# First attention of a transformer block: token parts kept twice, the next chunk prepared in other slots, residual taken out by bank, SBUF-only steps moved to GpSimd

**Profiler page.** The page is one execution under the profiler, slowest core; times in us unless marked ns, Lnnn a source line. Parts: engine busy times, 40 slices in busy tenths (PEclk is TensorE's granted clock), DMA queues, the critical chain, the costliest instruction groups (busy, mean ns, idle before and its releaser), DMA issues. The chain is left out here.

```text
span 2307.7 us, 48690 instructions
## 1 busy us (share of the span) xinstructions
PE 2015.2 (87%) x13983; PEld 1747.0 (76%) x13983; DVE 1665.1 (72%) x4189; ACT 1456.9 (63%) x3617; POOL 868.8 (38%) x1569
## 2 busy tenths in 40 slices
PE   2899898988988998479999998899999968599997
PEld 1677777777777777358898897788889867488775
DVE  3567777767777676578888886688888857444658
ACT  2667676766767665348878886588888843245442
POOL 1343434334343432015454442254545433540505
PEclk7989999999999999689999999999999975899999
DMA  3100000000010000710000000000000011243625
GB/s 123 29 15 15 25 14 24 23 19 19 19 33 14 14 15 10 264 38 1 0 0 0 0 0 0 1 0 0 0 0 0 0 65 66 83 163 111 197 92 163
DMA packets 66377, 95.42 MB, mean 41 GB/s; under 512 B 7472, under 2 KB 56496, under 8 KB 66096
## 3 DMA queue, kind: packets, MB, share of 16 engines
q1 hardware_dynamic: 60080, 76.97, 10.3%
q0 software_dynamic: 6144, 16.79, 2.3%
HBM read 51.00 MB, written 38.54 MB: 39 GB/s over the span
## 5 line engine op out<-in xcount | busy, mean ns | idle before, releaser
L398 POOL TENSOR_SCALAR wa_prob<-wa_prob,wa_rinv 128x192 f32<-128x192 f32 x512 | 242.1, 487 | 521.7 <-DVE wa_rinv L567 521.6
L1098 ACT CAST la_pThi<-la_b_t 128x512 fp32r<-128x512 f32 x512 | 292.7, 588 | 141.9 <-PE la_b_t L1414 134.0
L1169 DVE TENSOR_TENSOR la_pTlo<-la_b_t,la_pThi 128x512 fp32r<-128x512 f32 x520 | 346.4, 683 | 43.3 <-ACT la_pThi L1098 40.5
L1037 POOL TENSOR_SCALAR la_prob<-la_prob,la_rinv,la_level 128x1024 f32<-128x1024 f32 x256 | 305.2, 1202 | 78.5 <-DVE la_rinv L1280 78.5
L1271 DVE TENSOR_REDUCE la_nmax<-la_b_s 128x1 f32<-128x1024 f32 x256 | 310.9, 1215 | 24.1 <-PE la_b_s L1403 24.1
L1414 PE MATMUL la_b_t<-la_ident,la_prob 128*128 128x128 f32 x2048 | 303.4, 277 | 11.5 <-DVE la_pTlo L1169 5.0
L1111 ACT ACTIVATE la_prob<-la_b_s,la_nmax 128x1024 f32<-128x1024 f32 x256 | 288.3, 1126 | 7.1 <-DVE la_nmax L1271 4.9
L1414 PEld LDWEIGHTS la_b_t<-la_ident,la_prob 128*128 128x128 f32 x2048 | 235.7, 141 | 62.8 <-DVE la_pTlo L1169 35.9
L1423 PE MATMUL la_b_o<-la_pThi,la_v_st 128*128 128x256 f32 x1024 | 268.9, 296 | 0.0
L1423 PE MATMUL la_b_o<-la_pTlo,la_v_st 128*128 128x256 f32 x1024 | 253.4, 281 | 0.0
L1403 PE MATMUL la_b_s<-la_khi,la_q_now 128*128 128x512 f32 x512 | 221.1, 432 | 14.0 <-ACT la_prob L1111 14.0
(11 more groups left out here) (318 smaller groups left out, 5360.1 us busy)
## 6 DMA issues: line engine op xcount, KB each, us to landing
x_sorted<-la_zeros SPq DMA_DIRECT2D x10, 1024.0 KB
ex_arena<-x_sorted SPq DMA_DIRECT2D x80, 128.0 KB, 2.3
y_sorted<-ex_arena SPq DMA_DIRECT2D x80, 128.0 KB, 1.7
ex_arena<-in_experts SPq DMA_DIRECT2D x9, 768.0 KB, 4.0
wa_xa<-in_x SPq DMA_DIRECT2D x8, 512.0 KB, 5.2
wa_v_st<-wa_v_st SPq DMA_DIRECT2D x16, 256.0 KB
wa_xr<-in_x SPq DMA_DIRECT2D x8, 512.0 KB, 3.9
x_scratch<-wa_xr SPq DMA_DIRECT2D x8, 512.0 KB, 2.7
```

The source lines that it names most:

```text
L398: x = nc.gpsimd.tensor_scalar(p, p, rinv[:, r, hd:hd + 1], 1.0, ALU.mult, ALU.mult)
L1037: nc.gpsimd.tensor_scalar(p, p, rinv[:, h:h + 1], level[:, h, j:j + 1], ALU.mult, ALU.mult).then_inc(S["pn"], 1)
L1098: nc.scalar.copy(pT[0][:, 4 * j:4 * j + 4, h % 2, :], b_t[j % 2][:].rearrange("p (k n) -> p k n", k=4)).then_inc(S["thi"], 1)
L1169: return nc.vector.tensor_tensor(out, psum, hi.bitcast(F32), ALU.subtract)
```

**Starting point.**

| | before |
|---|---|
| time, median of 3 runs | 2310.14 us |
| the profiled execution: its own time | 2309.46 us |
| its span in the trace | 2307.7 us |
| TensorE busy | 2015.2 us (87%) |
| VectorE busy | 1665.1 us (72%) |
| ScalarE busy | 1456.9 us (63%) |
| GpSimd busy | 868.8 us (38%) |
| projections of the first attention in the trace, first to last | 65.0 to 886.5 us |

**Task.**

```python
h = _layernorm(x, axis=-1) * (1 + ca) + sa
...
q = (x @ Wq).reshape(B, S, H, Dh)      # H = 16, Dh = 64; k and v alike
...
scores = jnp.einsum('bihd,bjhd->bhij', q, k) * scale
allowed = (j <= i) & (j >= i - W)      # W = 64
scores = jnp.where(allowed[None, None, :, :], scores, jnp.finfo(scores.dtype).min)
attn = jax.nn.softmax(scores, axis=-1)
out = jnp.einsum('bhij,bjhd->bihd', attn, v).reshape(B, S, H * Dh)
return out @ Wo
...
x = x + ga * _L0_attn_ref(h, ...)      # ca, sa, ga: rows made from the condition c
h = _layernorm(x, axis=-1) * (1 + cb) + sb
x = x + gb * _L0_ffn_ref(h, ...)       # latent attention and a mixture of 8 experts, not touched
```

**Modification.**

- `hT`, the transposed modulated tokens in high and low part, is kept twice, and chunks alternate between the two homes; the loop over chunks is unrolled by two, so the mask array shrinks from four entries to two.
- In slot 7 both `h_transposes` and the splitting that follows are placed earlier, in another order of banks.
- `o_sum` is added in place of partitions: `half` gets 128 partitions and each half of a head pair stays in the partitions of its output.
- The residual is in two parts: `gate` on VectorE reads PSUM, `add_residual` on GpSimd adds in SBUF. The next `out_proj` waits for `gate` of the bank's two tiles only.
- The subtraction `o_lo`, the layer norm's normalising and `add_residual` run on GpSimd.
- The first value of the inverse root is a power of -0.5 on GpSimd, where before a square root on ScalarE and a reciprocal on VectorE made it. Moments, variances, roots and modulation stand one or more slots earlier or are spread over slots 3 to 6.

```diff
+        minus_half = sb("minus_half", [P, CT], F32)
...
-        hT = [sb(f"hT{s}", [P, KD, CH], F32R) for s in ("hi", "lo")]
+        hT = [[sb(f"hT{i}{s}", [P, KD, CH], F32R) for s in ("hi", "lo")] for i in range(2)]
...
-        half = sb("half", [DH, 2, CH], F32)
+        half = sb("half", [P, CH], F32)
...
         USES = []
-        for w in range(SLOTS):
+        for w in range(SLOTS - 1):
             USES += [("klo", w), ("qlo", w)] + [("vlo", n) for n in VALUES[w]]
-        USES += [("hlo", k) for k in range(KD)]
+        USES += [("klo", SLOTS - 1), ("hlo", 0), ("qlo", SLOTS - 1), ("hlo", 1)]
...
-                slot(counts(eng, 0), counts(eng, 1), 0, w, lambda i: i >= 0, True)
-            with eng.Fori(1, NG - 1) as g:
-                for w in range(SLOTS):
-                    slot(counts(eng, g), counts(eng, g + 1), g, w, lambda i: True, True)
+                slot(counts(eng, 0), counts(eng, 1), 0, 0, w, lambda i: i >= 0, True)
+            with eng.Fori(0, (NG - 2) // 2) as n:
+                for par, g in ((1, 2 * n + 1), (0, 2 * n + 2)):
+                    for w in range(SLOTS):
+                        slot(counts(eng, g), counts(eng, g + 1), g, par, w, lambda i: True, True)
             for w in range(SLOTS):
-                slot(counts(eng, NG - 1), None, NG - 1, w, lambda i: True, False)
+                slot(counts(eng, NG - 1), None, NG - 1, 1, w, lambda i: True, False)
             for w in range(4):
-                slot(counts(eng, NG), None, NG, w, lambda i: i < 0, False)
+                slot(counts(eng, NG), None, NG, 0, w, lambda i: i < 0, False)
...
+            nc.gpsimd.memset(minus_half[:], -0.5).then_inc(S["init"], 1)
...
+            def root(need):
+                need("var", 1, apart=True)
+                nc.gpsimd.tensor_tensor(rstd[:], var[:], minus_half[:], ALU.pow).then_inc(S["rs"], 1)
 
             def modulate(nxt, m, t):
+                if t == 0:
+                    nxt("nwt", 3, apart=True)
+                nc.gpsimd.tensor_scalar(xa[:, t, :], xa[:, t, :], mv[:, t, 0:1], rstd[:, t:t + 1],
+                                        ALU.subtract, ALU.mult).then_inc(S["xn"], 1)
                 nxt("xn", t + 1, apart=True)
...
+            def o_lo(need, i):
+                need("ohi", i + 1, apart=True)
+                nc.gpsimd.tensor_tensor(oT[1][:], o_sum[:], oT[0][:].bitcast(F32), ALU.subtract).then_inc(S["olo"], 1)
+
+            def add_residual(need, t):
+                need("xr", 0)
+                need("res1", t + 1 - CT, apart=True)
+                nc.gpsimd.tensor_tensor(xr[:, t, :], xr[:, t, :], gated[:, t % 2, :], ALU.add).then_inc(S["res2"], 1)
...
+                root(need)
                 for t in range(CT):
                     modulate(need, 0, t)
 
-            def slot(need, nxt, g, w, live, more):
+            def slot(need, nxt, g, par, w, live, more):
+                if live(w - 4):
+                    o_lo(need, w - 4)
                 if live(w - 1):
                     normalise(need, w - 1, 0)
                 if live(w):
                     halo_in(need, w)
                 if live(w - 1):
                     normalise(need, w - 1, 1)
+                if w == 4 and live(-1):
+                    add_residual(need, 2)
+                    add_residual(need, 3)
+                if live(w - 1):
                     normalise(need, w - 1, 2)
                     normalise(need, w - 1, 3)
                 if live(w):
                     halo_out(need, w)
-                if more and w in (5, 6):
-                    modulate(nxt, g + 1, 2 * (w - 5))
-                    modulate(nxt, g + 1, 2 * (w - 5) + 1)
+                if w == 3 and live(-1):
+                    add_residual(need, 0)
+                    add_residual(need, 1)
+                if more and 3 <= w < 3 + CT:
+                    modulate(nxt, g + 1, w - 3)
+                if more and w == 1:
+                    root(nxt)
             pool.wait_ge(S["init"], INIT)
             chunks(pool, begin, slot)
+            for t in range(2, CT):
+                add_residual(counts(pool, NG), t)
...
-                nc.scalar.copy(half[:, hd, :], b_o[DH:P, :]).then_inc(S["oc"], 1)
+                nc.scalar.copy(half[DH * hd:DH * hd + DH, :], b_o[DH * (1 - hd):DH * (1 - hd) + DH, :]).then_inc(S["oc"], 1)
...
-            def root(need):
-                need("var", 1)
-                nc.scalar.activation(rstd[:], var[:], ACT.Sqrt).then_inc(S["sd"], 1)
-
-            def h_hi(need, k):
+            def h_hi(need, par, k):
                 need("hT", k + 1)
-                nc.scalar.copy(hT[0][:, k, :], x_bank("hlo", k)[:]).then_inc(S["hhi"], 1)
+                nc.scalar.copy(hT[par][0][:, k, :], x_bank("hlo", k)[:]).then_inc(S["hhi"], 1)
 
             def begin(need, g):
-                root(need)
                 act.wait_ge(S["init"], INIT)
                 for k in range(KD):
-                    h_hi(need, k)
-
-            def slot(need, nxt, g, w, live, more):
+                    h_hi(need, 0, k)
+
+            def slot(need, nxt, g, par, w, live, more):
                 if live(w):
                     k_hi(need, w)
+                if more and w == SLOTS - 1:
+                    h_hi(nxt, 1 - par, 0)
                 if live(w - 2):
                     t_hi(need, w - 2, 0)
                 if live(w - 3):
...
                     t_hi(need, w - 2, 1)
                 if live(w - 1):
                     exp(need, w - 1, 1)
+                if more and w == SLOTS - 1:
+                    h_hi(nxt, 1 - par, 1)
                 if live(w - 2):
                     t_hi(need, w - 2, 2)
                 if live(w):
                     for n in VALUES[w][:1]:
                         v_hi(need, n)
-                if more and w == SLOTS - 1:
-                    h_hi(nxt, 0)
                 if live(w - 1):
                     exp(need, w - 1, 2)
-                if more and w == SLOTS - 1:
-                    h_hi(nxt, 1)
                 if live(w - 2):
                     t_hi(need, w - 2, 3)
                 if live(w - 3):
...
                         v_hi(need, n)
                 if live(w - 3):
                     o_hi(need, w - 3)
-                if more and w == 2:
-                    root(nxt)
             chunks(act, begin, slot)
...
-                nc.vector.tensor_tensor(o_sum[DH * hd:DH * hd + DH, :], b_o[0:DH, :], half[:, hd, :], ALU.add).then_inc(S["oa"], 1)
-
-            def o_lo(need, i):
-                need("ohi", i + 1)
-                lo(oT[1][:], o_sum[:], oT[0][:], "olo")
+                rows = slice(DH * hd, DH * hd + DH)
+                nc.vector.tensor_tensor(o_sum[rows, :], b_o[rows, :], half[rows, :], ALU.add).then_inc(S["oa"], 1)
 
             def moments(need):
                 need("x", 16)
...
                 nc.vector.tensor_scalar(var[:], mv[:, :, 1], EPS_LN, None, ALU.add).then_inc(S["var"], 1)
 
             def inverse_roots(need):
-                need("sd", 1)
-                nc.vector.reciprocal(rstd[:], rstd[:]).then_inc(S["rs"], 1)
                 need("rs", 1)
                 newton_rsqrt(nc, dve, rstd[:], var[:], newton[:], lambda k: need("nwt", k), S["nwt"])
 
-            def normalise(need):
-                for t in range(CT):
-                    nc.vector.tensor_scalar(xa[:, t, :], xa[:, t, :], mv[:, t, 0:1], rstd[:, t:t + 1],
-                                            ALU.subtract, ALU.mult).then_inc(S["xn"], 1)
-
-            def h_lo(need, k):
+            def h_lo(need, par, k):
                 need("hhi", k + 1)
-                lo(hT[1][:, k, :], x_bank("hlo", k)[:], hT[0][:, k, :], "hlo")
-
-            def first_mask(need, g):
+                lo(hT[par][1][:, k, :], x_bank("hlo", k)[:], hT[par][0][:, k, :], "hlo")
+
+            def first_mask(need, g, par):
                 need("ttr", 0)
-                nc.vector.tensor_copy(mask0[:], mask[:, bass.ds(g & (NC - 1), 1), :].rearrange("p o d -> p (o d)")).then_inc(S["mask"], 1)
+                at = mask[:, 1, :] if par else mask[:, bass.ds((g >> 1) & 1, 1), :].rearrange("p o d -> p (o d)")
+                nc.vector.tensor_copy(mask0[:], at).then_inc(S["mask"], 1)
                 need("mask", 1)
 
-            def residual(need, g, t):
+            def gate(need, g, t):
 
                 need("wo", 0)
-                need("xr", 0)
                 need("res2", t - 1 - CT)
                 nc.vector.tensor_tensor(gated[:, t % 2, :], b_wo[t // 2][:, D * (t % 2):D * (t % 2) + D],
                                         of_batch(g - 1, 2), ALU.mult).then_inc(S["res1"], 1)
-                need("res1", t + 1 - CT)
-                nc.vector.tensor_tensor(xr[:, t, :], xr[:, t, :], gated[:, t % 2, :], ALU.add).then_inc(S["res2"], 1)
 
             def residual_moments(need, t):
                 need("res2", t + 1 - CT)
...
                 moments(need)
                 variances(need)
                 inverse_roots(need)
```

(138 more changed lines are left out.)

**Estimate beforehand.** The prediction took TensorE to set the time in the steady part of the first attention, with waits at chunk boundaries and for the residual; 2310 - 53 + 5 = 2262 us, range 2242 to 2286.

**After the run.** Run time went up by 2.7%.

The changed kernel takes 2372.81 us, the median of four runs (2368.83 to 2373.11), against 2310.81 us: a ratio of 1.0266, 95% interval 1.0248 to 1.0284. The forecast was 2262 us, faster.

What follows compares the result with a forecast made beforehand.

Steps and rivals of the forecast that it cites:

- rises to some 55% and stays mostly off the path: First attention: GpSimd's load, with the added subtractions, normalising and adding, reaches some 55% and mostly does not set the time.
- 5 us at the start and the end: The first chunk's preparation and the last residual become some 5 us longer through GpSimd's added work.
- An estimated 1.5 us for `o_lo` on GpSimd: Each subtraction of 128x512 on GpSimd takes an estimated 1.5 us; 64 of them take about 94 us.
- the prediction's 47 us for normalising and adding: First attention: normalising and adding give GpSimd about 47 us of work besides the subtractions.
- The gain that was forecast, 53 us: Shorter TensorE waits at chunk boundaries and for the residual: three quarters of the 71 us at stake, 53 us.
- the 65.2 us of waits that the change aimed at: TensorE's waits in 700 us: residual 21.6, transposed tokens' low parts 16.1, last queries' bank 11.1, values 9.0, modulated tokens 7.4.
- the 71 us that I had put at stake: TensorE's waits over the first attention: 40 us at seven chunk boundaries, with 21.6 and 9.0 us, 71 us in all.
- The way to the other side: GpSimd, held by late o_lo or an addition, delays probabilities and low output; 64 slots lose over 1 us each: about 2325 us.

**Why the prediction was wrong.**

**The main cause.** The change lost 62 us (2372.8 against 2310.8) because one step, the subtraction `o_lo` that makes the low part of each head pair's output (the output less its rounded high part), was moved from VectorE to GpSimd and put in line there behind work for the next chunk. With this step alone back on VectorE the changed kernel took 2292.5 us, 80 us less, and faster than before. With it left on GpSimd, but ahead of the residual additions and the modulation, it took 2300.2 us, 73 us less. In the kernel before, moving this step alone cost 70 us (2378.1 us). Hence everything else in the change was worth about 18 us together, and this part took 80. Both halves of the 80 can be seen in the profiled executions, which differ by 75.2 us: TensorE is idle 55.6 us less with the step back on VectorE, and the same matmuls keep it busy 19.6 us less, at a granted clock of 0.96 against 0.93 in the 700 us in the middle of the stage.

**The step that failed: that GpSimd's load "rises to some 55% and stays mostly off the path".** The sum gave GpSimd's added work no price but 5 us at the start and the end. The load was even lower than I had said, 47% over the 700 us in the middle of the stage (327.9 us busy). But a share of busy time tells nothing of when a step comes. GpSimd works in order: at the end of a slot, the last probabilities, a halo copy and a tile of the next chunk (steps of 1.21, 0.74 and 0.72 us) came before `o_lo` although its input had been ready for more than 4 us. That tile is not needed before slot 7, the last of the chunk's eight slots (one per pair of heads). Two engines waited for `o_lo`: the output projection on TensorE (46.4 us of waits in 700 us), and on VectorE `o_add`, the addition for the next pair, which can't overwrite the sum that `o_lo` reads (90.5 us). The forecast's sum priced neither, and the prediction nowhere names the second.

**The durations.** An estimated 1.5 us for `o_lo` on GpSimd was close enough (1.28 us, against 0.68 on VectorE in the kernel before and 0.84 in the changed kernel with the step back there). This was not the loss: with the same duration at another place in line the kernel got 73 us back. That GpSimd takes about twice VectorE's time for an elementwise step with two inputs is also what the Trainium skill says (GPSIMD Engine Reference, section Engine selection), and here the trace agrees, with 1276 ns in the changed kernel against 681 ns in the kernel before. Normalising was undersized: the prediction's 47 us for normalising and adding are 64 steps of 735 ns, but one normalising of 128x256 took 1.22 us on GpSimd, against 0.42 on VectorE. With this step back on VectorE as well, the kernel took another 17 us less (2275.2 us).

**The gain that was forecast, 53 us.** The mechanism of the gain, fewer waits where one chunk passes to the next, was right, and it was hidden by the same kind of wait. The residual's wait fell from 21.6 to 3.2 us over 700 us, and the waits for the split tokens went. But the transposes, now earlier in slot 7, met GpSimd's modulation of the fourth tile at the end of slot 6, and TensorE waited for it at every boundary, up to 5.5 us; with `o_lo` back on VectorE slot 7 still stood at 19.4 us, against 16.6 before the change. With the modulation one slot sooner, and `o_lo` on VectorE, slot 7 took 11.8 us and the kernel 2238.2 us, a ratio of 0.9691 to the kernel before the change, or 70 us less (against 2308.5). Of the 65.2 us of waits that the change aimed at, 10.4 are left there in 700 us. That the gain nearly equals the 71 us that I had put at stake is partly luck: of the 70.5 us between the profiled executions 53.5 are idle time of TensorE, and 17.0 are its shorter busy time, for which the sum had no term; and the start of the first chunk, 6.8 us later than before the change, and two waits of about 4 us at the loop's jumps are already paid in it.

**The way to the other side** was named, a late `o_lo` on GpSimd, with 2325 us at over 1 us in each of 64 slots, and a chance of 0.08. For a late `o_lo` the mechanism was the right one; that probabilities would come late too does not show (TensorE's short idle times before their transposes are 7.0 us in 700 us, 8.0 before). It was undersized, and read as a thing that spreads over all slots: against the changed kernel with `o_lo` back on VectorE it is at most 0.6 us in slots 0 to 3 and 5.9, 3.6 and 2.1 us in slots 4 to 6, behind slots that end with work for the next chunk (slot 3 with residual additions as well). The prediction gives no ground for a chance of only 0.08 but the load, and none from the order of GpSimd's steps.

**Left out: the loop.** Two homes for the transposed tokens need a loop unrolled by two. This alone, in the kernel before, cost 9 us (2319.8 us, ratio 1.0038, 1.0021 to 1.0055). TensorE was idle no longer there; the same matmuls kept it busy for longer (2028.3 against 2015.2 us). Why is open. In the changed kernel TensorE also stood about 4 us at each of the loop's two jumps (7.9 us), which the prediction had not counted either.

**The start and the end.** I had allowed 5 us. The first chunk began 6.6 us later; with normalising back on VectorE that was 0.7 us. The end cost nothing: from the last projection to the end of the span it was 1421.0 us before and 1421.3 after.

**The clock.** The sum has no term for it. TensorE's busy time for the same matmuls makes about a quarter to over a half of the large differences: 19.6 of 75.2 us with `o_lo` back on VectorE, and 40.8 of 73.0 us with `o_lo` alone moved to GpSimd in the kernel before. The granted clock fell where TensorE's waits grew; that the waits are what lowers it is not shown.

**What to carry to other kernels.**

When a step is moved to an engine with room, don't ask how busy that engine is but what stands before the step in its order at the moment when the input is ready, and write down every engine that waits for the step, also the one that wants to overwrite its input. Work for the next stage belongs behind the steps that the current one waits for; the same step on the same engine cost about 80 us in one place and 8 in another. And before a change is undone because it lost time, take its parts singly: here two misplaced steps hid a gain of 3%. When a wait is priced, look at TensorE's busy time and granted clock too: what a wait costs can be twice what its rows show.

**What the runs showed of the hardware.**

- On GpSimd, `tensor_scalar` with a subtraction and a multiplication by two per-partition values took 1216 ns for 128x256, while `tensor_scalar` with two multiplications, one of them by a constant, took 0.42 us for 128x192 in the same kernel: nearly three times the time for a third more elements. The trace doesn't tell which of the differences does it.
- A power on GpSimd took 1040 ns for 128x4. It replaced a square root of 206 ns and a reciprocal of 173 ns, and took ScalarE's table loads of 1283 ns in the first attention from 16 to one.
- GpSimd's normalising of the probabilities (L398 in the kernel before and in the same kernel with `o_lo` on GpSimd) took a mean of 489 ns with `o_lo` on VectorE and 432 ns without it, both in 160 to 860 us:

```profile
L398 POOL TENSOR_SCALAR wa_prob<-wa_prob,wa_rinv 128x192 f32<-128x192 f32 x420 | 199.4, 489 | 433.1 <-DVE wa_rinv L567 433.1
```

```profile
L398 POOL TENSOR_SCALAR wa_prob<-wa_prob,wa_rinv 128x192 f32<-128x192 f32 x384 | 159.8, 432 | 417.2 <-DVE wa_rinv L573 417.2
```

  The longest fell from 948 to 666 ns. The Trainium skill (SBUF — State Buffer, section Who interferes with whom) says that a VectorE instruction with two SBUF inputs contends with a GpSimd instruction that reads SBUF. `o_lo` is such an instruction, and the trace agrees: in the kernel before all 62 of these 512 steps that took over 600 ns overlapped with `o_lo` on VectorE, though 55 shorter ones did too; with `o_lo` on GpSimd eight such steps are left, seven of them beside VectorE's residual addition, which has two inputs in SBUF as well.
- `o_lo` on VectorE took a mean of 682 ns in the kernel before and 838 ns in the changed kernel with the step put back, in the same shape. The trace doesn't tell why.
- The granted clock of TensorE over the 700 us was 0.98 before, 0.93 in the changed kernel and 0.99 with both waits for GpSimd gone. The trace shows two levels, the full clock (2.4 GHz) and half of it (1.2 GHz): TensorE stood at half for 31, 104 and 19 us of the 700. In the changed kernel it stood at half at each of the seven places where the transposes began again after a wait of about 5 us. The first four transposes there took 418 to 473 ns, the four that followed 272 to 329 ns; in the kernel before, where the waits were 1.2 and 1.9 us and the clock full, all eight took 272 to 329 ns. Waits are not the whole of it: with the loop alone unrolled TensorE's waits were as before, and it stood at half for 48 us instead of 31.
